# MoE layers of a small transformer: another order of ranking, and another division of the splitting work among the engines

### What does this kernel compute?

```python
logits = h @ gate_w.T                       # 16 experts
scores = jax.nn.softmax(logits.astype(jnp.float32), axis=-1)
topk_w, topk_idx = jax.lax.top_k(scores, K) # K = 6
cw = jnp.zeros((T, E), jnp.float32)
cw = cw.at[jnp.arange(T)[:, None], topk_idx].add(topk_w)
for e in range(E):
    g = h @ w_gate[e].T
    u = h @ w_up[e].T
    out = jax.nn.silu(g) * u @ w_down[e].T  # inner size 176
    y = y + cw[:, e:e + 1].astype(x.dtype) * out
```

### Which lines change?

1. The comparisons of the ranking go by halves: 16 experts as 8 against 8, then each half 4 against 4, and so on, two instructions for each level (8 instead of 30 for 16 experts, 6 instead of 14 for 8). The matrix of comparisons gets a gap after each batch so that the blocks of a level form one access pattern.
2. ScalarE casts the hidden highs, each after the silu of the following chunk. VectorE makes hidden lows one chunk later.
3. In layer 1 GpSimd makes all hidden lows and no lows of weights; VectorE makes those of the weights, one piece after each chunk.
4. The routers and the bias of layer 3 are loaded with the other small tensors at the start of the kernel, not at the start of each MoE.
5. The down weights of a unit start on a multiple of 256 columns, so that two of three pieces of layer 1 hold gate and up alone; ScalarE overwrites those once gate_up of the slot's last unit is done.

```diff
+    c.routers = {n: c.sb(f"router_{n}", [P, KC, e]) for n, e in (("L0", 8), ("L1", 16), ("L3", 16))}
+    c.bias = c.sb("expert_bias", [P, 16])
...
+    for n in ("L0", "L1", "L3"):
+        late.append((c.routers[n][:], d[n + "_router"].rearrange("(k p) e -> p k e", p=P)))
+    late.append((c.bias[:], down(d["L3_bias"])))
...
-    POOL_LOWS = {"L0": range(3, 8), "L1": range(2), "L3": [0, 1, 2, 3, 12, 13, 14, 15, 16]}[name]
+    POOL_LOWS = {"L0": range(3, 8), "L1": range(8), "L3": [0, 1, 2, 3, 12, 13, 14, 15, 16]}[name]
...
-            return unit_w(ww, u, 2 * KC * FT + ch * DM, DM)
+            return unit_w(ww, u, -(-2 * KC * FT // 256) * 256 + ch * DM, DM)
...
-                sp.dma_start(wr[:], d[name + "_router"].rearrange("(k p) e -> p k e", p=P)).then_inc(s_r, 16)
-                if shared:
-                    sp.dma_start(bias[:], d[name + "_bias"].rearrange("(o e) -> o e", o=1).to_broadcast([P, E])).then_inc(s_r, 16)
...
-                pe.wait_ge(s_r, 16 + 16 * shared)
+                pe.wait_ge(c.s_late, c.n_late)
...
+                def low(m):
+                    u, ch = divmod(m, NCH)
+                    if m >= 0 and u not in POOL_LOWS:
+                        wait(dve, s_hh, m + 1)
+                        hidden_low(dve, v, u, ch)
...
                         v.tensor_tensor(hf[i][0:rows, :], sg[i][0:rows, :], psGU[m % GU][0:rows, 1, :], ALU.mult).then_inc(s_h, 1)
-                        wait(dve, s_h, m + 1)
-                        wait(dve, s_y, (u - SETS + 1) * EX)
-                        v.tensor_copy(hh[u % SETS][ch][0:rows, :], hf[i][0:rows, :]).then_inc(s_hh, 1)
-                        if u not in POOL_LOWS:
-                            wait(dve, s_hh, m + 1)
-                            hidden_low(dve, v, u, ch)
+                        low(m - 1)
+                        if NCH > 1 and u >= 2 and u + 1 < U:
+                            ring.low(dve, v, (u + 1) * PU + ch)
+                    if u == U - 1:
+                        low(m)
...
-                    for j in range(E):
-                        kj = ranked[:, :, j]
-                        if j > 0:
-                            last = v.tensor_tensor(cmp_[:, :, 0:j, j], bc(kj, 2, j), ranked[:, :, 0:j], ALU.is_gt)
-                        if j < E - 1:
-                            last = v.tensor_tensor(cmp_[:, :, j + 1:, j], bc(kj, 2, E - 1 - j), ranked[:, :, j + 1:], ALU.is_ge)
+                    flat = ranked[:].rearrange("p b e -> p (b e)")
+                    s = E // 2
+                    while s:
+                        pair = flat.rearrange("p (q h i) -> p q h i", h=2, i=s)
+                        left, right = pair[:, :, 0, :], pair[:, :, 1, :]
+                        block = cmp_[:].rearrange("p (q r) -> p q r", r=2 * s * (E + 1))[:, :, 0:2 * s * E]
+                        block = block.rearrange("p q (e j) -> p q e j", j=E)
+                        v.tensor_tensor(block[:, :, 0:s, s:2 * s], bc(right, 2, s), bc(left, 3, s), ALU.is_gt)
+                        last = v.tensor_tensor(block[:, :, s:2 * s, 0:s], bc(left, 2, s), bc(right, 3, s), ALU.is_ge)
+                        s //= 2
                     link(last)
-                    link(v.tensor_reduce(rank[:], cmp_[:], AX.X, ALU.add))
+                    beaten = cmp_[:].rearrange("p (b r) -> p b r", b=B)[:, :, 0:E * E].rearrange("p b (e j) -> p b e j", j=E)
+                    link(v.tensor_reduce(rank[:], beaten, AX.X, ALU.add))
...
-                    for j in pieces_after(u):
+                    for i, j in enumerate([] if NCH > 1 else pieces_after(u)):
+                        wait(pool, s_hl, (u + LOOK) * NCH + i)
...
-                def silu(u):
+                def silu_one(u, ch):
+                    m, rows = u * NCH + ch, chunks[ch][1]
+                    wait(act, s_u, m + 1)
+                    wait(act, s_h, m - NB + 1)
+                    nc.scalar.activation(sg[m % NB][0:rows, :], psGU[m % GU][0:rows, 0, :], ACT.Silu).then_inc(s_sg, 1)
+                    hidden_high(m - 1)
+                    if m == U * NCH - 1:
+                        hidden_high(m)
+                def hidden_high(m):
+                    if m < 0:
+                        return
+                    u, ch = divmod(m, NCH)
+                    rows = chunks[ch][1]
+                    wait(act, s_h, m + 1)
+                    wait(act, s_y, (u - SETS + 1) * EX)
+                    nc.scalar.copy(hh[u % SETS][ch][0:rows, :], hf[m % NB][0:rows, :]).then_inc(s_hh, 1)
+                for u in range(LOOK):
                     for ch in range(NCH):
-                        m, rows = u * NCH + ch, chunks[ch][1]
-                        wait(act, s_u, m + 1)
-                        wait(act, s_h, m - NB + 1)
-                        nc.scalar.activation(sg[m % NB][0:rows, :], psGU[m % GU][0:rows, 0, :], ACT.Silu).then_inc(s_sg, 1)
-                for u in range(LOOK):
-                    silu(u)
+                        silu_one(u, ch)
                     high_next()
                 if rt:
                     rt.act_functions(act)
                 if early_kv:
                     for b in range(B):
                         following.act_V(act, psY[2 + b], b)
+                def high(j):
+                    if PU > 1 and j % PU < PU - 1:
+                        wait(act, s_u, (j // PU - ring.SLOTS + 1) * NCH)
+                    else:
+                        wait(act, s_y, (j // PU - ring.SLOTS * UPS + 1) * EX)
+                    ring.act_high(act, j)
                 for u in range(U):
-                    if u + LOOK < U:
-                        silu(u + LOOK)
-                    high_next()
-                    for j in pieces_after(u):
-                        act.wait_ge(s_y, (u + 1) * EX)
-                        ring.act_high(act, j)
+                    new = iter(pieces_after(u))
+                    for ch in range(NCH):
+                        if u + LOOK < U:
+                            silu_one(u + LOOK, ch)
+                        if ch == 0:
+                            high_next()
+                        for j in itertools.islice(new, 1):
+                            high(j)
...
-        m = np.concatenate([cut(g), cut(u), dn.reshape(n, P, -1)], axis=2)
-        gap = -m.shape[2] % MoeWeights.PIECE
-        return np.concatenate([m, np.zeros((n, P, gap), m.dtype)], axis=2).transpose(1, 0, 2).reshape(P, -1)
+        gap = np.zeros((n, P, -2 * KC * g.shape[2] % 256), g.dtype)
+        m = np.concatenate([cut(g), cut(u), gap, dn.reshape(n, P, -1)], axis=2)
+        return m.transpose(1, 0, 2).reshape(P, -1)
```

More of the change, by code:

```diff
@@ L1 @@
+import itertools
 import concourse.bass as bass
@@ L1865, in moe @@
 def moe(c, name, E, TOP, EX, chunks, downs, shared=False, after=None, out=None):
-    nc, d = c.nc, c.dram
+    nc = c.nc
     ring = c.rings[name]
@@ L1891, in moe @@
         rt = RotationTables(c, st) if after == "L2" else None
-        wr = sb("router", [P, KC, E])
-        bias = sb("bias", [P, E])
+        wr, bias = c.routers[name], c.bias
         xb = [sb(f"xb{p}", [P, KC, P]) for p in range(B)]
@@ L1901, in moe @@
         cw = sb("cw", [P, ES, B])
-        cmp_ = sb("cmp", [P, B, E, E])
+        cmp_ = sb("cmp", [P, B * E * (E + 1)])
         xh = sb("xh", [P, KC, T], F32R)
@@ L1910, in moe @@
         psY = [ps(f"psY{p}", [P, B, DM]) for p in range(4)]
-        s_r = S("router_loaded")
         s_xt, s_xb, s_lg, s_lc = S("x_transposed"), S("xb_copied"), S("logits_made"), S("logits_copied")
@@ L2143, in _ @@
                     link(v.reciprocal(val[:], tmp[:]))
-                    dve.wait_ge(s_r, 32)
+                    dve.wait_ge(c.s_late, c.n_late)
                     link(v.tensor_tensor(key[:], val[:], bc(bias[:], 1, B), ALU.add))
```

### What does the profiler show before the change?

How to read it: one execution, slowest core, us unless ns; L and a number is a source line. 1 busy time by engine, 2 the same in 40 slices (tenths; PEclk the granted TensorE clock), 3 DMA queues, 4 the chain that set the end, 5 groups by cost and what they waited for, 6 DMA issues and landing times. The chain is left out here.

```text
span 417.4 us, 7052 instructions; the slowest of 8 cores (403.1 to 417.4 us)
## 1 busy us (share of the span) xinstructions
PE 347.0 (83%) x2476; PEld 270.2 (65%) x2476; DVE 290.4 (70%) x681; ACT 155.8 (37%) x316; POOL 171.5 (41%) x167
## 2 busy tenths in 40 slices
PE   6588999689958687799769996899778998695995
PEld 2366889666944365479669984566445555294995
DVE  4547889836888557565988996365746666439997
ACT  3564667317312274043323312054312255132430
POOL 0671551700032592026616713873425530124562
PEclk9898999999998898898857887788765589988799
DMA  7979514200009000082420003700000000160000
GB/s 208 293 130 181 183 39 191 75 2 2 2 7 332 3 0 2 0 258 100 127 100 2 1 2 139 202 2 2 0 2 0 2 2 1 47 258 2 0 2 26
DMA packets 12417, 30.51 MB, mean 73 GB/s; under 512 B 4567, under 2 KB 8285, under 8 KB 10462
## 3 DMA queue, kind: packets, MB, share of 16 engines
q1 hardware_dynamic: 12382, 30.06, 23.8%
HBM read 29.79 MB, written 0.26 MB: 72 GB/s over the span
## 5 line engine op out<-in xcount | busy, mean ns | idle before, releaser
L128 POOL TENSOR_TENSOR moe_wl<-moe_raw,moe_wh 128x768 fp32r<-128x768 f32 x25 | 46.9, 1893 | 30.6 <-ACT moe_wh L120 30.5
L120 ACT CAST moe_wh<-moe_raw 128x768 fp32r<-128x768 f32 x47 | 37.4, 834 | 28.9 <-PE L1moe_psY L2029 19.3
L1272 ACT ACTIVATE L_pT<-L_psE 128x1024 f32<-128x1024 f32 x20 | 20.5, 1024 | 41.0 <-PE L_psE L1236 41.0
L1251 DVE TENSOR_REDUCE L_mxp<-L_psS 128x8 f32<-128x1024 f32 (+2 forms) x24 | 24.7, 1044 | 14.7 <-PE L_psS L1227 14.7
L424 POOL TENSOR_TENSOR moe_wl<-moe_raw,moe_wh 128x1024 fp32r<-128x1024 f32 x9 | 21.7, 2414 | 7.4 <-ACT moe_wh L414 6.8
L128 DVE TENSOR_TENSOR moe_wl<-moe_raw,moe_wh 128x768 fp32r<-128x768 f32 x24 | 24.7, 1058 | 0.0
L414 POOL CAST moe_wh<-moe_raw 128x1024 fp32r<-128x1024 f32 x8 | 10.1, 1265 | 29.2 <-PE l_psY L551 13.0
L2016 PE MATMUL L1moe_psGU<-L1moe_xh,moe_wh 128*128 128x256 f32 (+1 forms) x96 | 22.0, 315 | 0.0
L75 PE MATMUL L_psE<-nothing 128*128 128x512 bf16 x62 | 18.8, 437 | 3.8 <-PEq L1958 3.8
L2016 PE MATMUL L1moe_psGU<-L1moe_xh,moe_wl 128*128 128x256 f32 (+1 forms) x96 | 21.1, 305 | 0.0
L2016 PE MATMUL L1moe_psGU<-L1moe_xl,moe_wh 128*128 128x256 f32 (+1 forms) x96 | 20.9, 303 | 0.0
(11 more groups left out here) (394 smaller groups left out, 1084.0 us busy)
## 6 DMA issues: line engine op xcount, KB each, us to landing
moe_raw<-in_L_pack SPq DMA_DIRECT2D x15, 1152.0 KB, 8.1
moe_raw<-in_L_attn SPq DMA_DIRECT2D x12, 512.0 KB, 7.7
moe_raw<-in_L_pack SPq DMA_DIRECT2D x2, 768.0 KB, 8.2
x<-in_x SPq DMA_DIRECT2D x1, 256.0 KB, 2.9
w_L1q<-in_L_xattn_Wq SPq DMA_DIRECT2D x1, 256.0 KB
w_L1d<-in_L_xattn_Wkv_dca SPq DMA_DIRECT2D x1, 256.0 KB
w_L1o<-in_L_xattn_Wo SPq DMA_DIRECT2D x1, 256.0 KB
w_L2q<-in_L_xattn_Wq SPq DMA_DIRECT2D x1, 256.0 KB
```

The costliest lines, as they stand in the source:

```text
L120: copy(self.c.wh[:, s], self.c.raw[:, s]).then_inc(self.s_hi, 1)
L128: ops.tensor_tensor(self.c.wl[:, s], self.c.raw[:, s], self.c.wh[:, s].bitcast(F32), ALU.subtract).then_inc(self.s_lo, 1)
L1251: v.tensor_reduce(dst[:, :, :, i], src[:, :, :, a:z], AX.X, ALU.max, negate=True).then_inc(s_mx, 1)
L1272: nc.scalar.activation(pT[m % 2][:], psE[:], ACT.Exp, scale=SCALE).then_inc(s_ex, 1)
```

### What were the times without the change?

| what | value |
|---|---|
| median of 3 runs | 418.94 us |
| the profiled execution: its own time | 419.15 us |
| its span (slowest core, core 2) | 417.4 us |
| spans of the 8 cores | 403.1 to 417.4 us |
| mean granted TensorE clock, by core | 0.861 to 0.920 |
| busy: PE / DVE / ACT / POOL | 347.0 / 290.4 / 155.8 / 171.5 us |
| layer 0 MoE, first gate_up matmul; comparisons; rank reduction | 98.7 us; 109.9 to 111.5 us; at 111.7 us |
| layer 1 MoE, first gate_up matmul; comparisons; rank reduction | 181.6 us; 202.0 to 209.4 us; at 209.6 us |
| layer 3 MoE, first gate_up matmul; comparisons; rank reduction | 366.3 us; 375.7 to 380.5 us; at 382.3 us |
| layer 1 MoE, GpSimd lows of weights 128x768 | 15, mean 1884 ns |
| VectorE lows of weights 128x768, whole kernel | 24, mean 1058 ns |
| layer 1 MoE, VectorE casts to hidden high | 24, mean 551 ns |
| layer 1 MoE, VectorE hidden lows / GpSimd hidden lows | 18, mean 679 ns / 6, mean 737 ns |

### Did it help?

Faster: a run takes 4.4% less time than it did.

The kernel after took 407.42 us (median of 9 runs, 399.98 to 414.92) beside 420.79 us for the kernel before (10 runs, 417.28 to 423.21). The ratio is 0.956, with a 95% interval of 0.947 to 0.965: faster by about 4.4%. (The ratio leaves out disturbed runs, in which a pair of cores had a granted clock of about 0.85; most runs of the kernel after were such ones, so the plain ratio of the two medians is only 0.968.) The profiled execution of after took 402.45 us, with a span of 400.6 us on core 6.

What follows compares the result with a forecast made beforehand. TensorE was taken to bound most of the layer 1 MoE, with VectorE holding it up around the ranking. Savings of 8 + 5.5 + 2 + 1 - 0.3 = 16 us took 418.9 to about 403; predicted 403.5 us, range 397 to 411.

Steps and rivals of the forecast that it cites:

- In most of the layer 1 MoE TensorE is the bound: Layer 1 MoE: TensorE busy all of 10 us, 83 matmuls at clock 0.81; only around the ranking does VectorE hold it up.
- The comparisons take 7.6 us, 6 us of it saved: Layer 1 ranking: eight comparisons of about 0.2 us replace thirty, saving 6 us of VectorE time.
- Layer 1 returns 8 us: 5 us of wait, 3 us of slow clock: Layer 1 MoE: TensorE's 6.1 us gap shrinks to about 1 us and the slow-clock stretch, about 3 us lost, vanishes.
- 15 weight lows on VectorE, three of them ahead of the gates, about cancel the casts and hidden lows there: Layer 1, ahead of the gates: three added weight lows of about 1.06 us about cancel the casts and lows leaving VectorE.
- The casts: Layer 1: casts leave VectorE along with hidden lows; no separate size was given for them.
- Layer 3: 5.5 us by the ranking: Layer 3 MoE: the ranking loses 5 of its 6.5 us, so about 5.5 us return.
- The bias load: 2 us: Layer 3: router matmuls wait for the bias load, 4.4 us idle, though activations were being copied; removing that returns 2 us.
- Layer 0: 1 us: Layer 0: fewer comparisons and no casts on VectorE return 1 us.
- The end: 0.3 us lost by ScalarE's cast: Very end of the kernel: ScalarE's cast adds a hop, losing 0.3 us.
- The rival, gate_up waiting in each unit for VectorE's lows: Layer 1: gate_up waits 2 us per unit in 5 units, plus clock falls; near 421 us, unlikely (slower by over 0.5%: 0.04).
- The milder rival, a clock that stays lower, 410 us: Whole kernel: the clock stays lower once idle time is filled, giving 410 us; called likelier than the slower case, no chance given.

### Why was the prediction right or wrong?

The prediction was 403.5 us (397 to 411), and the kernel took 407.42 us in the median of its runs beside 420.79 us for before, with a ratio of 0.956. The direction and the size of the gain were forecast (16 us; measured 13.4 us between the medians and 16.8 us between the profiled spans, 417.4 to 400.6), but the terms of the sum were off on both sides and the close total is in part luck. On the slowest core of each kernel the layer 1 MoE gave 12.8 us where 8 was forecast and the layer 3 MoE 8.6 us where 7.5 was; the layer 0 MoE lost 4.0 us where 1 was to be gained. The attention stages, for which nothing was forecast, gave 6.1 us in layers 2 and 3 and lost 6.9 us in layers 0 and 1; in the medians of all cores they lost 0.9, 0.7 and 0.2 us, so that is mostly the spread between cores.

**The main cause.** The gain comes first of all from the layer 1 MoE: 77.8 us before, 66.5 us after, with 10.8 to 12.7 us gained on every core. GpSimd's subtractions of the weights (15 of about 1.9 us) had stretched VectorE's instructions that began beside them: hidden lows (two inputs in SBUF) of 0.43 us in the median took up to 1.96 us, casts to the hidden high (one input in SBUF) of 0.29 us up to 1.60 us on seven cores, a comparison 1.85 us. Ahead of the comparisons the casts and hidden lows took 9.8 us of VectorE on a core at full clock where 3.9 us is their unstretched time. So the comparisons began 27.8 us into the stage and the first addition to x came at 33.3 us, and TensorE, whose down matmuls need those additions, waited 6.9 us and then ran at the lower level of its clock (0.50, 1.2 GHz) for a while. After the change the comparisons begin 22.9 us in, the additions at 25.2 us, and neither the wait nor the lower clock occurs. With everything but the new ranking the stage took 69.4 us, so the division of the splitting work (with the new layout of the weights) gives 8.4 of the 11.3 us. With the ranking by halves alone it took 75.3 us. With GpSimd's subtractions of the weights put back alone it took 75.5 us.

**Point by point.**

- *"In most of the layer 1 MoE TensorE is the bound"*, from a window with 83 matmuls at clock 0.81. This step held only in part. In the same 10 us a core at clock 1.00 had TensorE busy 8.58 us (77 matmuls) and VectorE 9.52 us; 10 us earlier its TensorE was busy all 10 us (89 matmuls). And the two cores at clock 0.81 took 79.3 and 78.1 us for the stage, the six others 77.3 to 78.0 us: the lower clock was nearly hidden, which speaks against TensorE as the bound in most of the stage. VectorE's time outside the wait mattered too, and the sum had no term for it.
- *The comparisons take 7.6 us, 6 us of it saved.* Right on the core that was read, where three comparisons were stretched to about 1.85 us. On six of the eight cores they took 4.3 us, with one stretched; after the change they take 1.1 us on all.
- *Layer 1 returns 8 us: 5 us of wait, 3 us of slow clock.* The mechanism was right, the size too small: 11.3 us. The wait was expected to shrink from 6.1 to 1 us and is gone, and the stage is faster in other windows too.
- *15 weight lows on VectorE, three of them ahead of the gates, about cancel the casts and hidden lows there.* True of unstretched durations (3.9 us leave, 3.8 us come), wrong for the trace: 9.8 us left, and the comparisons began 4.9 us earlier in the stage. The prediction had named the stretching and then put its removal ahead of the gates at nothing. With GpSimd's weight lows put back alone, one hidden low of VectorE took 10.29 us during six subtractions of GpSimd.
- *The casts.* They were counted as VectorE time that leaves. Put back on VectorE alone, they cost the stage 5.3 us (71.8), but without the move of the weights' lows their move gave nothing (75.5 beside 75.3 us; a harsher case, since six of GpSimd's subtractions then ran back to back, and at most three before). With the cast on VectorE, GpSimd's low starts beside VectorE's subtraction and takes 1.39 us instead of 0.74. For the whole kernel the loss from casts on VectorE was within the noise (ratio 0.966 beside 0.956).
- *Layer 3: 5.5 us by the ranking.* Mis-sized. With the old ranking put back alone the stage took 53.1 us, and 49.7 us with the new one: 3.4 us. The 6.5 us of ranking were read from a core on which three comparisons were stretched; on six of eight cores two were, and the comparisons took 4.9 us. The new ones take 1.7 us, so 3.2 us leave there and not 5. With the new ranking alone, four cores without a wait for the bias took 51.1 to 52.6 us beside 53.2 us in the kernel before, so the ranking gives less without the rest of the change; why, no run shows. The comparisons of this layer (tile view, min/median/max ns), before on the core that was read and on core 0, and after on core 6:

```profile
L2161 DVE TENSOR_TENSOR L3moe_cmp<-L3moe_key x15: 150/178/1855, 375.7 to 380.4; 128x30 f32<-128x30 f32 x1, 128x28 f32<-128x28 f32 x1, 128x26 f32<-128x26 f32 x1, 128x24 f32<-128x24 f32 x1
...
L2161 DVE TENSOR_TENSOR L3moe_cmp<-L3moe_key x15: 153/177/207, 363.3 to 368.0; 128x30 f32<-128x30 f32 x1, 128x28 f32<-128x28 f32 x1, 128x26 f32<-128x26 f32 x1, 128x24 f32<-128x24 f32 x1
...
L2170 DVE TENSOR_TENSOR L3moe_cmp<-L3moe_key x4: 179/195/829, 364.2 to 365.6; 128x128 f32<-128x128 f32 x1, 128x64 f32<-128x64 f32 x1, 128x32 f32<-128x32 f32 x1, 128x16 f32<-128x16 f32 x1
```

- *The bias load: 2 us.* Right on mechanism, wrong on size for the cores that count. The 4.4 us of idle time that was quoted is the sum of two waits over the same stretch, 2.0 us of TensorE's matmuls and 2.5 us of its weight loads, to rounding. Two of eight cores waited for it (TensorE 1.5 and 2.0 us), and their layer 3 stage took 58.8 and 58.2 us instead of the 53.2 to 55.0 of the others: about 5 us, as the clock fell behind the wait (0.54 and 0.78 in two stretches of 5 us on the first of them). With the early load alone all cores took 53.1 to 54.5 us, and the kernel 417.13 us beside 422.42 us. The six other cores did not wait for it, and it gives them nothing.
- *Layer 0: 1 us.* Where the clock did not fall there, 31.6 us became 31.0 us. On four of eight cores of after the clock fell to 0.50 behind the transposes and the stage took 35.6 us; before, this befell one core (36.3 us) and two more in part, with the early loads alone two cores (36.3 and 36.4 us). So it happens without the change; whether the change makes it more frequent, single profiled executions don't show. On the slowest core of after it took back 4 us.
- *The end: 0.3 us lost by ScalarE's cast.* About right: from VectorE's last multiplication to the end of the span 5.3 to 5.4 us became 5.8 us, on each of four cores read.
- *The rival, gate_up waiting in each unit for VectorE's lows.* Not seen: two short waits of 1.3 and 0.9 us in the whole stage. It does begin to show once VectorE has the casts as well: 4 waits, 4.8 us in all, the longest 2.6 us.
- *The milder rival, a clock that stays lower, 410 us.* Not seen in the profiled executions: the mean granted clock of the cores was 0.861 to 0.920 before and 0.910 to 0.935 after.

The Trainium skill, on its page "SBUF — State Buffer", section "SBUF: two separate sides", says that VectorE and GpSimd share a pair of ports as an exclusive lock, for which a VectorE instruction competes if it has two SBUF inputs (against a GpSimd instruction that reads SBUF) or runs in a two-port mode; the loser waits for the whole instruction. By that rule, the traces agree on who is hit: VectorE's multiplication with one input in PSUM stays at 403 to 424 ns on all cores of these kernels in the layer 1 MoE, while the hidden low with both inputs in SBUF ranges from 410 to 10,293 ns. The casts, with one SBUF input, were hit as well (0.29 us to 1.60 us), which fits the rule only if they ran in a two-port mode; the trace does not name the mode. In the kernel before, a hidden low waited for about one subtraction (at most 1.96 us); with GpSimd's weight lows put back alone, one waited for a run of six.

### What carries over to other kernels?

Before you cost a move of work between VectorE and GpSimd, look at the spread of one instruction's duration, not at its mean: a minimum of 0.42 and a maximum of 1.95 us for the same shape is a reason to look at what the other engines did beside the slow ones, and the move can then be worth more, or less, than the durations say. Keep GpSimd's instructions with SBUF inputs short and apart where VectorE has a deadline. Read what bounds a stage on a core at full clock too: here the same 10 us had TensorE busy 10.00 us at clock 0.81 and 8.58 us at clock 1.00. Read a duration on more than one core before it becomes a term of the sum: the comparisons took 7.6 us on the core that was read and 4.3 us on six others. And load small tensors well before they are needed: only two of eight cores paid for the late one, but those set the time.

### What did the runs show of the hardware?

- A VectorE subtraction of 128x256 took 10.29 us beside six consecutive GpSimd subtractions of 128x768 (10.79 us together). In this case it was not let through between two of them. In the kernel before it was: on core 0 a hidden low ran from 202.73 to 204.67 us while three subtractions ran back to back from 200.70 to 206.33 us.
- A cast of 128x256 or 112x256 to fp32r, with one SBUF input, took 0.29 us alone and 0.93 to 1.60 us (once 2.99 us) when it began during one of GpSimd's subtractions, in the kernel before. It ended soon after that subtraction though the next one had begun: on core 0 one ran from 196.13 to 197.72 us beside subtractions from 195.73 to 197.57 and from 197.53 to 199.42 us. VectorE's multiplication with one input in PSUM stayed at 0.40 to 0.42 us.
- The hindrance goes both ways: GpSimd's hidden low took 1.39 us instead of 0.74 us when VectorE's 0.95 us subtraction had begun just ahead of it. In the kernel after, VectorE's subtraction of 128x768 took 1.16 us in the median and up to 1.50 us on core 4, beside GpSimd's hidden lows.
- A 10 us window that holds a single wait of TensorE of 2.6 us (VectorE making the highs) has a mean granted clock of 0.83; the window that ends the wait of 6.9 us in the kernel before has 0.51.
- In the profile of before, cores 2 and 3 had a granted clock of 0.81 through most of the layer 1 MoE, while cores 0 and 1 of the same die had 1.00 there except around their wait for the additions. Windows of core 0:

```profile
230.00:240.00 10.00, 8.58 (x77) 7.84 (x76) 9.52 (x17) 3.35 (x6) 7.79 (x14) 1.00 0.01 2
```

and of core 3:

```profile
230.00:240.00 10.00, 10.00 (x80) 9.57 (x81) 9.52 (x17) 3.74 (x7) 8.13 (x7) 0.81 0.01 2
```

The Trainium skill, "TensorE: Matmul & The Clock Gate", section "Seeing it yourself", describes a current limiter at 13/16 of the clock (0.81) that takes a whole die. The value agrees with the trace, the extent does not: here it was two of the four cores, and the measurement decides. What chose the pair, no run here shows.
